# A decoder layer on eight cores: the first attention's causal mask moved from TensorE's scores to zeros that GpSimd writes into the exponentials

### What is the reference?

```python
# x: (8, 256, 1024); 32 query heads in 8 groups of 4, one key/value head per group, head size 32
q, k = rope(q), rope(k)                                  # first attention alone
scores = einsum('bkgqd,bkmd->bkgqm', qg, k) / sqrt(32)
scores = where(tril(ones((s, s))), scores, -inf)         # first attention alone
attn = softmax(scores, axis=-1)
out = einsum('bkgqm,bkmd->bkgqd', attn, v)
x = x + out @ Wo
# x = x + cross-attention(layernorm(x), ctx)  (no mask)
# x = x + fp8 block-quantised linear(layernorm(x))
```

### Which lines change?

In units 0 to 6 of the first attention the scores are computed without the mask, and GpSimd writes zeros over the future positions of the exponentials' two diagonal blocks (4 heads x 128 columns each); the values wait for that. Unit 7 keeps the matmuls of the mask. In the first attention ACT does the exponentials ahead of the projected tile's high part (slot 25, was 26; the high part is at 9, that is, slot 1 of eight for both), the maxima come at slot 13 (was 12), the values at 30 (was 29), with the steps counted from it. GpSimd's split of the context comes at slot 75, where it was before the fourth output chunk's split. Some output steps come one slot later.

```diff
+CONTEXT_AT = 75
...
+OUT_AT_CAUSAL = {sl + (sl >= 69 and sl not in (72, 73)): steps for sl, steps in OUT_AT.items()}
-TIMES = [Offsets(high=9, low=10, maxes=12, turn=15, scores=23, exps=26, pv=29, den=1, refine=5, high2=6, low2=7,
-                 out=OUT_AT),
+TIMES = [Offsets(high=9, low=10, maxes=13, turn=15, scores=23, exps=25, pv=30, den=1, refine=5, high2=6, low2=7,
+                 out=OUT_AT_CAUSAL),
...
-            for c in range(CHUNK["O0.3"]):
+            def zero_future(u):
+
+                for kt in range(2):
+                    block_probs = probs[u % 2][:, kt, :, kt * P:(kt + 1) * P]
+                    pool.wait_ge(exp_done, 2 * u + kt + 1)
+                    nc.gpsimd.affine_select(out=block_probs, in_=block_probs, compare_op=ALU.is_ge, fill=0.0, base=0,
+                                            pattern=[[0, G], [1, P]], channel_multiplier=-1).then_inc(masked, 1)
+
+            for c in range(HI_FIRST):
                 split(c)
-            split_context()
-            for c in range(CHUNK["O0.3"], CHUNK["Q1.2"]):
+            for sl in range(TIMES[0].slots):
+                if (k := late_task(sl, TIMES[0].exps)) is not None and k[0] < UNITS - 1:
+                    zero_future(k[0])
+                if sl in HI_AT[0]:
+                    split(HI_AT[0][sl])
+                if sl == CONTEXT_AT:
+                    split_context()
+            for c in range(CHUNK["V1.0"], CHUNK["Q1.2"]):
                 split(c)
...
             def scores(attn, u):
+                mask_here = causal and u == UNITS - 1
...
-                if causal:
+                if mask_here:
                     for g in range(G):
                         nc.tensor.matmul(by_block_of_heads[:, g, 1, P:S], identb[:, :], mask_kq[:, :],
                                          start=True, stop=False)
...
-                                                    start=i == 0 and not (causal and kt),
-                                                    stop=i == 3 and (kt == 1 or not causal),
+                                                    start=i == 0 and not (mask_here and kt),
+                                                    stop=i == 3 and (kt == 1 or not mask_here),
...
-                if causal:
+                if mask_here:
                     for g in range(G):
                         last = nc.tensor.matmul(by_block_of_heads[:, g, 0, 0:P], identb[:, :], mask_kq[:, :],
...
             def pv_and_sums(attn, u):
                 pe.wait_ge(exp_done, (n + 1) * 2)
+                if attn == 0 and u < UNITS - 1:
+                    pe.wait_ge(masked, (n + 1) * 2)
```

More of the change, by code:

```diff
@@ L272, in decoder_layer @@
         exp_done = sem("exp_done")
+        masked = sem("masked")
         pv_done = sem("pv_done")
```

### Where does the old version spend its time?

One profiled execution on the slowest core, in us unless ns is written; L12 is line 12 of the kernel. 1 busy time (PEld: TensorE's weight loads), 2 busy tenths in 40 slices (PEclk: granted clock), 3 DMA queues, 4 the chain that ended last, 5 costly groups with the idle time before them and its releaser, 6 DMA issues.

```text
span 263.7 us, 6235 instructions; the slowest of 8 cores (260.1 to 263.7 us)
## 1 busy us (share of the span) xinstructions
PE 239.9 (91%) x2651; PEld 198.5 (75%) x2651; DVE 151.9 (58%) x291; ACT 113.8 (43%) x180; POOL 152.0 (58%) x81
## 2 busy tenths in 40 slices
PE   2779999999999999899999999999999989699995
PEld 2769998778777767488998878877767468478783
DVE  2665755557666760562655455666663269998322
ACT  1372522645475436304376257666574732110000
POOL 4289573427697633005469955677679985581500
PEclk9999999999999999999999999999999999959999
DMA  6999322853112200029940642215071005000022
GB/s 135 334 332 295 144 71 91 262 183 143 36 48 82 80 4 2 0 79 272 307 144 0 241 159 82 82 25 217 2 263 62 0 2 159 0 0 2 0 80 80
DMA packets 9119, 29.66 MB, mean 113 GB/s; under 512 B 1146, under 2 KB 1540, under 8 KB 9092
## 3 DMA queue, kind: packets, MB, share of 16 engines
q1 hardware_dynamic: 8496, 28.22, 33.4%
q10 hardware_dynamic: 596, 1.05, 1.1%
HBM read 28.22 MB, written 1.05 MB: 111 GB/s over the span
## 4 chain that ended last, share of the span: by engine, by line
PE 62%; DVE 17%; ACT 10%; issue 4%; POOL 3%; DMA 3%; SPq 0%; ACTq 0%; DVEq 0%
PE acc L829 10%; PE acc L998 9%; PE acc L831 8%; PE acc L830 8%; PE heads L945 6%; ACT probs_a L525 4%; PE heads L983 4%; ACT probs_b L525 3%; PE heads L831 3%; PE heads L829 3%; PE heads L830 3%; DMA xres<-in_x 3%; DVE mx L756 2%; PE acc L959 2%; POOL w_raw L433 1%
## 5 line engine op out<-in xcount | busy, mean ns | idle before, releaser
L347 POOL TENSOR_TENSOR w_lo<-w_raw,w_hi 128x1024 fp32r<-128x1024 f32 x44 | 105.7, 2421 | 78.2 <-ACT w_hi L485 78.2
L485 ACT ACTIVATE w_hi<-w_raw 128x1024 fp32r<-128x1024 f32 x44 | 44.9, 1056 | 9.6 <-POOL w_raw L433 5.8
L756 DVE TENSOR_REDUCE mx<-heads 128x4 f32<-128x1024 f32 (+1 forms) x32 | 33.5, 1088 | 22.7 <-PE heads L950 13.2
L829 PE MATMUL acc<-ht_hi,w_hi 128*128 128x256 f32 x144 | 43.3, 301 | 0.0
L830 PE MATMUL acc<-ht_hi,w_lo 128*128 128x256 f32 x144 | 40.6, 282 | 0.0
L831 PE MATMUL acc<-ht_lo,w_hi 128*128 128x256 f32 x144 | 40.6, 282 | 0.0
L829 PEld LDWEIGHTS acc<-ht_hi,w_hi 128*128 128x128 f32 x144 | 27.3, 190 | 4.5 <-issue 3.3
L830 PEld LDWEIGHTS acc<-ht_hi,w_lo 128*128 128x128 f32 x144 | 27.4, 190 | 0.2
L831 PEld LDWEIGHTS acc<-ht_lo,w_hi 128*128 128x128 f32 x144 | 27.4, 190 | 0.0
L829 PE MATMUL acc<-w_hi,on_hi 128*128 128x512 f32 x44 | 18.7, 425 | 3.0 <-DVE on_lo L775 3.0
L525 ACT ACTIVATE probs_a<-heads 128x1024 f32<-128x1024 f32 (+1 forms) x16 | 13.8, 917 | 10.1 <-PE heads L983 6.7
(11 more groups left out here) (195 smaller groups left out, 506.2 us busy)
## 6 DMA issues: line engine op xcount, KB each, us to landing
w_raw<-in_chunks SPq DMA_DIRECT2D x44, 512.0 KB, 5.7
xres<-in_x SPq DMA_DIRECT2D x4, 256.0 KB, 5.8
c_raw_lo<-in_ctx SPq DMA_DIRECT2D x2, 512.0 KB, 7.4
out_x<-xres ACTq DMA_DIRECT2D x4, 256.0 KB, 2.0
bo_sb<-in_bo SPq DMA_DIRECT2D x1, 512.0 KB, 5.5
c_raw_hi<-in_chunks SPq DMA_DIRECT2D x1, 512.0 KB, 5.9
c_raw_lo<-in_chunks SPq DMA_DIRECT2D x1, 512.0 KB, 8.0
h_raw_hi<-in_chunks SPq DMA_DIRECT2D x1, 512.0 KB, 5.4
```

The costliest lines, as they stand in the source:

```text
L347: tensor_tensor(lo, raw_place(c), hi.bitcast(FP32), ALU.subtract).then_inc(lo_split[PLACE[c]], 1)
L485: return nc.scalar.activation(dst, src, ACT.Copy)
L756: nc.vector.reduce_max(mx[n % 2][:, qt, :].rearrange("p (g d) -> p g d", d=HD)[:, :, 0], by_block_of_heads[:, :, qt, 0:nk], AX.X).then_inc ...
L829: high = nc.tensor.matmul(dst, left[0], right[0], start=first, stop=False)
```

### How long did it take before?

| what | value |
|---|---|
| time, 3 runs | 266.14 us median (265.48 to 267.35) |
| the profiled execution: its own time | 265.44 us |
| its span on the slowest core, core 2 | 263.7 us (all cores 260.1 to 263.7) |
| busy share PE, DVE, ACT, POOL | 91%, 58%, 43%, 58% |
| chain that ended last, shares | PE 62%, DVE 17%, ACT 10%, issue 4%, POOL 3%, DMA 3% |
| starts of three units' exponentials in that chain, first attention | 64.54, 73.17, 81.81 us |
| one projection step there (3 matmuls, starts 0.12 us apart) | 0.36 us |
| values and sums of one unit in that chain (L998 x32) | 1.44 us |
| maxima reduced on DVE (L756 x2) in the unit at 76.54 us | 1.83 us |
| GpSimd between its splits at 104.6 and 120.7 us | idle |

### What was expected?

The prediction took nearly full PE and a chain through all engines to bound the first attention; five periods (3.7 us), the output-step period (0.4) and unit 6's scores (0.5) sum to 4.6 us gained: 261.5 us, range 259.9 to 263.7.

### Did it help?

New time over old: 0.9877, so faster.

| | before | after | ratio, 95% interval |
|---|---|---|---|
| first timing, 15 runs each | 267.0 us | 263.26 us | 0.9877 (0.9833 to 0.9921) |
| second timing (13 and 4 runs) | 267.85 us | 261.88 us | 0.9776 (0.9742 to 0.981) |
| spans of cores whose clock was granted in full throughout (the two profiled executions) | 260.5 us | 255.3 to 256.3 us | |

The account below looks back on a forecast made before the run.

Parts of the forecast that it names:

- The chain before runs through scores, DVE's rotation, high part, exponentials, maxima: First attention, mid-way: this chain through all engines sets a unit's 8.63 us; PE idles 0.59 us before the maxima.
- The exponentials start when the scores end: First attention, ACT: exponentials no longer wait behind rotation and high part, starting at about 71.99 instead of 73.17 us.
- One projection step moves from behind the maxima into time in which PE would wait: First attention, PE: one projection step of 0.36 us a unit goes before the maxima, filling time PE would wait.
- A unit gains 0.75 us, PE keeps 0.6 us of idle: First attention, per unit: maxima 0.38 us earlier and a 0.36 us projection step moved; PE keeps some 0.6 us idle.
- the prediction's sum: First attention: exponentials end at 73.50, then high part 0.39, low part 0.42, three handovers; maxima near 74.45, against 74.83 us.
- Five periods, 0.4 us for the period with output steps, 0.5 us for the scores of unit 6: 4.6 us: First attention's total: five periods gain 3.7 us, the period before the last unit's maxima 0.4, unit 6's scores 0.5.
- GpSimd's zeros are hidden: First attention, GpSimd: selects of 0.9 us each, the second ending near 74.4 us, before values start near 76.
- Behind the first attention the gain lasts, so the time is 261.5 us: After the first attention: PE stays the limit, so the gain should last; 261.5 us, range 259.9 to 263.7.

### Why the kernel became faster, and where the prediction went wrong

The main cause: in the first attention a unit's period (from the maxima of one unit to those of the next) fell from 8.64 to 7.74 us, because both limits of it were shortened together: PE's own work, and a loop through DVE and ACT that PE had to wait for. Five such periods give 4.5 us, and the unmasked scores of unit 6, behind them, the other 0.5 us; behind the first attention a core whose clock was granted in full is 5.0 us ahead (119.07 to 114.03 us), and at the last transposes 5.2 us. The forecast had the mechanism but two of its terms wrong in size: what a unit gains (0.75 us forecast, 0.90 us measured), and the slowest core's lag behind a full-clock core, which it left as it had been.

- *The chain before runs through scores, DVE's rotation, high part, exponentials, maxima.* Right but for its first link. On the chain of waits of the kernel before there is no scores' matmul in this stretch; the rotation follows the turn of the maxima (their transposes, L959) in DVE's order:

```profile
70.50 0.23 PE acc L959 x2
...
71.10 0.42 DVE rope_c L652
...
72.37 0.44 DVE acc L655
...
72.89 0.04 ACT part L507
...
73.17 1.52 ACT probs_b L525 x2
...
74.83 0.38 PE heads L938 x4
```

- *The exponentials start when the scores end.* Right, and it is the key of the change. Before, ACT did the projected tile's high part first and that waited for DVE's rotation, so the exponentials began at 73.17 us although the scores ended at 72.39. With the masks moved alone, this wait stayed, the period remained at 8.64 us and PE's idle before the maxima grew from 0.59 to 1.02 us. With the exponentials ahead alone the period stayed at 8.63 us too, since the low part, now behind them, ended the same 0.60 us of idle. So the parts do not add up to the whole: the masks are worth nothing in the old order and 0.5 us a period in the new one (8.27 us with the whole new order and the masks kept, 7.74 us without them).
- *One projection step moves from behind the maxima into time in which PE would wait.* Right: 0.36 us a period. With maxima and values back in their old slots the period was 8.10 us.
- *A unit gains 0.75 us, PE keeps 0.6 us of idle.* This step failed in both halves, though the mechanism in it is right: the period gained 0.90 us, and PE kept 0.12 us. By the prediction's sum the maxima start 4.11 us behind their turn (74.45 us against 70.34, first line below); in the trace after it is 3.90 us (58.93 against 55.03). Of the 0.21 us, 0.10 lie in the scores: the sum took the start of the last four mask matmuls (71.99 us) for the end of the scores, and left in the first four, which it had priced at 0.31 us. The last scores' matmuls came 1.44 us behind the turn before (second line below) and 1.22 us after.

```profile
70.34 0.38 PE L959 MATMUL acc<-ident,mx 128*128 128x128 f32 x2
...
71.78 0.28 PE L983 MATMUL heads<-mneg,ones_r 32*128 32x256 f32 x4
```

The other 0.11 us lie in the handovers from exponentials to high part, low part and maxima: 0.14 us had been taken for them, and they came to 0.03, because the high part began 0.11 us before the recorded end of the exponentials. From turn to maxima a unit so gained 0.59 us, and behind the maxima 0.31 us. The 0.6 us of idle did not follow from the prediction's own terms: 0.59 us of idle, plus 0.5 us of work taken out, less 0.75 us of period, leaves 0.34 us. In the changed kernel both limits end almost together: PE is busy 7.63 us of a 7.75 us unit, and the maxima start 0.10 us after the low part ends, the same distance as where PE clearly waited for it (0.10 us with the order alone changed, 0.11 us with the old slots).
- *Five periods, 0.4 us for the period with output steps, 0.5 us for the scores of unit 6: 4.6 us.* The last term was right: from the maxima of unit 7 to the transposes behind the first attention it took 28.47 us before, 28.45 us with the order alone changed and the masks kept, and 27.95 us after. The rest was a miscount: five periods gained and not six, those up to the maxima of unit 7, and the one with output steps among them gained as much as the others (8.63 to 7.75 us). The maxima of unit 2 stood where they had (47.41 and 47.38 us), since the first maxima come a slot later. So 4.6 us were forecast and 5.0 us measured on full-clock cores: the gain of a unit forecast too small, the count of units too large. That the sum came near is in part luck.
- *GpSimd's zeros are hidden.* Right. Two selects took 1.22 us, 0.63 us each by its own record, not the 0.9 us estimated from 128 columns, and the zeros ended 1.57 us before the values. With each select done twice that room was used up and the period grew to 7.94 us. The context's split fell into idle time, as forecast (101.4 to 108.0 us).
- *Behind the first attention the gain lasts, so the time is 261.5 us.* The gain lasts (5.0 us behind the first attention, 5.2 us at the last transposes), but taking it from the median of the slowest of eight assumed, without a reason, that the slowest core lags as far behind a full-clock core in both kernels. As far as is recorded, this is why the first timing lies 1.8 us above the forecast although a full-clock core gained more than forecast: the lag was 3.2 us in the one profiled execution before (263.7 against 260.5 us) and 5.7 us in the first timing of the changed kernel (261.3 against 255.6). The first timing gave 3.7 us less (267.0 to 263.26), the second 6.0 us less (267.85 to 261.88). Of the changed kernel, full-clock cores took 255.6 us in the first and 256.1 us in the second timing, practically the same; the slowest cores took 261.3 us at a mean clock of 0.975 in the first and 259.9 us at 0.986 in the second. So 1.4 us between the two timings of the same kernel go with the lower clock and not with the change. The kernel before moves as much: its slowest cores took 265.8 us at 0.980 in the second timing and 263.9 us at 0.991 in a later one on another chip. In the second timing, where both kernels were recorded side by side, the slowest core's lag was 4.3 us before and 3.8 us after, so that timing does not show the change making low clock likelier. How the slowest cores of the kernel before stood in the first timing was not recorded, so why the gain looked smaller there stays open. The forecast of 1.7% lies between the two ratios and inside neither interval.

Every core of both profiled executions had the clock at 1.00 from 20 to 215 us; lower values stood only in the stretches 8 to 20 us and 215 to 245 us, and on other cores each time (0.72 and 0.94 on core 2 after, 1.00 and 1.00 on core 0). In both stretches PE waits for layer normalisation or quantisation on DVE (2.8 us in the first and 4.0 us in the second on core 2). Such waits alone do not lower the clock: core 3 after, at 1.00 in both stretches, waits 2.5 and 4.3 us for DVE there. Why one core loses clock and another does not is not shown.

The Trainium skill ("TensorE: Matmul & The Clock Gate", section "What's actually happening") says that the clock is passed at one of two levels, half or full, by how busy the engine has lately been, and that how much of a kernel's start runs at half differs from run to run. The means here fit a mixture of those two levels.

### What carries over to other kernels?

When an engine shows a small repeated idle before one step, look at what else is queued ahead of the releaser on its own engine: here the exponentials had waited behind an unrelated copy on ACT, itself waiting for DVE, and began at 73.17 us although the scores that they need had ended at 72.39. Work taken off the limiting engine was worth nothing while such a loop set the period (8.64 us with and without the masks), and shortening the loop gained less than half of the whole while the work stayed (8.27 against 7.74 us): count both to the same point, and make both changes together. For a kernel on several cores, forecast the full-clock core first and then add what the slowest core loses to its clock; compare kernels at equal clock before looking for a lost gain.

### What did the runs show of the hardware?

- GpSimd's select over 4 heads of 128 columns (128x512, f32, in place) took 0.63 us, against 0.29 us for 128 columns: by these two, an estimate of 0.18 us fixed and 0.9 ns a column. The two-input subtraction beside it took 2.4 us for 1024 columns, 2.3 ns a column.
- The Trainium skill ("GPSIMD Engine Reference", section "4.1 Engine selection") has one-input operations at roughly line rate and two-input ones about twice as slow as on VectorE. The trace agrees that one input is much cheaper; the factor of two against VectorE is not shown by a run here.
- GpSimd's selects in every unit did not slow the engines beside them: DVE was busy 5.84 us and ACT 4.87 us a unit with and without them.
- The lower clock went with a lag of the slowest core of eight: it took 3.8 us more than a full-clock core in the second timing of the changed kernel (259.9 against 256.1 us) and 5.7 us more in the first (261.3 against 255.6), about as much as the whole change gains.
